# Quantising the FFN's weights inside the first five steps of a fused attention-and-FFN kernel

### What is the reference?

```python
def fp4_quant_dequant(x):
    xb = x.reshape(shape[:-1] + (shape[-1] // BLOCK, BLOCK))
    scale = jnp.maximum(jnp.max(jnp.abs(xb), axis=-1, keepdims=True) / 6.0, 1e-12)
    xn = xb / scale
    idx = jnp.searchsorted(_MID, jnp.abs(xn))
    return (_GRID[idx] * jnp.sign(xn) * scale).reshape(shape)

def fp4_linear(x, w):
    return jnp.einsum('bsk,nk->bsn', fp4_quant_dequant(x), fp4_quant_dequant(w))

q = (x @ Wq + bq) / sqrt(dk);  k = x @ Wk + bk;  v = x @ Wv + bv
ctx = softmax(causal(q @ k.T)) @ v
x = layernorm(x + ctx @ Wo + bo)
h = silu(fp4_linear(x, w_gate)) * fp4_linear(x, w_up)
out = layernorm(x + fp4_linear(h, w_down))
```

### Which lines change?

The setup is cut to what attention needs. The FFN weights come in three parts: FIRST and SECOND (two halves of gate and up) and DOWN. DVE does the nine operations of each part in steps 0 to 4, between the operations of the first tiles (the first five of FIRST still in the setup), and ACT makes the rounding constant with one `Abs` in the place of two operations of DVE. POOL no longer quantises weights. TensorE turns the weights at the ends of steps 2 and 4 and at the head of step 3; the split follows there. The copies and the spreading of biases in the attention setup go partly from DVE to ACT, and the loads are put in another order, with w_down loaded later, into the upper columns of probs. The quantising of one part and its place in the steps, from DVE's program in the order helpers, setup, head of step 3, behind the `exp_bias` of a step, and end of a step:

```diff
-            dve.wait_ge(ffn_loaded, 16 * 5)
-            w_scales(second, 1, -SIXTH / NUDGE, ALU.min)
-            w_scales(first, 0, -SIXTH / NUDGE, ALU.min)
-            w_div(first, 0)
-            w_magics(first, 0)
...
-            w_add(first, 0)
-            w_subtract(first, 0)
...
-            w_times_scale(first, 0)
-            w_scales(down, 0, SIXTH / NUDGE, ALU.max)
...
-            w_div(down, 0)
-            w_magics(down, 0)
...
-            w_add(down, 0)
-            w_subtract(down, 0)
-            w_times_scale(down, 0)
-            for n, (bank, hi, lo) in enumerate(w_banks):
-                dve.wait_ge(w_hi_set, n + 1)
-                dve.tensor_tensor(lo, bank, hi.bitcast(F32), ALU.subtract).then_inc(w_lo_set, 1)
+            def w_max(n):
+                dve.tensor_reduce(wamax[:, n % 2, :, :], w_blocks(w_raw[n]), AX.X, ALU.max,
+                                  apply_absolute_value=True).then_inc(w_quant[n], 1)
+            def w_scales(n, sixth, clamp):
+                dve.wait_ge(w_quant[n], W_MAX)
+                dve.tensor_scalar(wscale[:, n % 2, :, :], wamax[:, n % 2, :, :], sixth, 6e-12 * sixth,
+                                  ALU.mult, clamp).then_inc(w_quant[n], 1)
...
+                dve.reciprocal(winv[:, n % 2, :, :], wdiv[:, n % 2, :, :]).then_inc(w_quant[n], 1)
+            def w_times_inv(n):
+                dve.wait_ge(w_quant[n], W_INV)
+                dve.tensor_tensor(w_blocks(w_raw[n]), w_blocks(w_raw[n]), w_spread(winv, n),
+                                  ALU.mult).then_inc(w_quant[n], 1)
+            def w_magics(n):
+                dve.wait_ge(w_abs[n], 1)
+                dve.tensor_scalar(w_magic[n].bitcast(F32R), w_magic[n], 1.5 * SPREAD, None,
+                                  ALU.max).then_inc(w_quant[n], 1)
...
+            def w_rest(n):
+                bank, hi, lo = w_banks[n]
+                dve.wait_ge(w_hi_set, n + 1)
+                dve.tensor_tensor(lo, bank, hi.bitcast(F32), ALU.subtract).then_inc(w_lo_set, 1)
...
             rest_of_work(0, *first_work[1])
+            dve.wait_ge(first_loaded, 16 * 3)
+            w_max(FIRST)
+            w_scales(FIRST, -SIXTH / NUDGE, ALU.min)
...
             rest_of_work(0, *first_work[2])
+            w_times_inv(FIRST)
             rest_of_work(0, *first_work[3])
...
+                if t == 3:
+                    for item in range(FIRST_BANKS, GU_BANKS):
+                        w_rest(item)
...
+                if t == 0:
+                    w_magics(FIRST)
+                    w_add(FIRST)
+                elif t == 1:
+                    w_times_scale(FIRST)
+                elif t == 2:
+                    w_magics(SECOND)
+                    w_add(SECOND)
+                elif t == 3:
+                    wait(dve, down_loaded, 16)
+                    w_max(DOWN)
+                    w_scales(DOWN, SIXTH / NUDGE, ALU.max)
+                elif t == 4:
+                    w_magics(DOWN)
+                    w_add(DOWN)
...
+                if t == 0:
+                    w_subtract(FIRST)
+                    wait(dve, second_loaded, 16)
+                    w_max(SECOND)
+                    w_scales(SECOND, -SIXTH / NUDGE, ALU.min)
+                elif t == 1:
+                    w_times_inv(SECOND)
+                elif t == 2:
+                    for item in range(FIRST_BANKS):
+                        w_rest(item)
+                    w_subtract(SECOND)
+                    w_times_scale(SECOND)
+                elif t == 3:
+                    w_times_inv(DOWN)
+                elif t == 4:
+                    w_subtract(DOWN)
+                    w_times_scale(DOWN)
+                    for item in range(GU_BANKS, len(w_banks)):
+                        w_rest(item)
```

On TensorE (the setup, then the places in the steps: the head of steps 3 and 5, the ends of steps 2 and 4), then ACT, then POOL:

```diff
+            turn_w(0, raw_q)
+            turn_w(1, raw_k).then_inc(turned_w, 1)
+            do_work(0, *first_work[0])
...
+            do_work(0, *first_work[1])
...
+            do_work(0, *first_work[2])
+            pe.wait_ge(proj_lo_set, work_counted(0, *first_work[2]))
+            do_work(0, *first_work[3])
...
+                if t == 3:
+                    wait(pe, w_quant[SECOND], W_READY)
+                    for item in range(FIRST_BANKS, GU_BANKS):
+                        turn_gate_up(item)
+                    wait(pe, w_lo_set, GU_BANKS)
+                elif t == 5:
+                    wait(pe, w_lo_set, len(w_banks))
...
+                if t == 2:
+                    wait(pe, w_quant[FIRST], W_READY)
+                    for item in range(FIRST_BANKS):
+                        turn_gate_up(item)
+                elif t == 4:
+                    wait(pe, w_quant[DOWN], W_READY)
+                    for item in range(GU_BANKS, len(w_banks)):
+                        turn_down(item)
...
-            pe.wait_ge(w_lo_set, len(w_banks))
             for t in range(BATCH * TILES + LAG):
                 step(0, t, BATCH * TILES)
...
+            def w_hi(n):
+                bank, hi, _ = w_banks[n]
+                act.wait_ge(turned_ffn, n + 1)
+                act.activation(hi, bank, ACT.Copy).then_inc(w_hi_set, 1)
+            def w_size(n):
+                act.wait_ge(w_quant[n], W_TIMES_INV)
+                act.activation(w_magic[n], w_raw[n], ACT.Abs, scale=SPREAD).then_inc(w_abs[n], 1)
...
-            pool.tensor_tensor(blocks(up), blocks(up), spread(winv[:, 1, :], DW // BLOCK), ALU.mult).then_inc(up_quant, 1)
...
-            pool.tensor_tensor(blocks(up), blocks(up), spread(wscale[:, 1, :], DW // BLOCK), ALU.mult).then_inc(up_quant, 1)
```

More of the change, by code:

```diff
@@ L62, in groups @@
     return i // CHUNK + 1
[L66 to L73, removed]
+FIRST, SECOND, DOWN = range(3)
+W_MAX, W_SCALE, W_DIV, W_INV, W_TIMES_INV, W_MAGIC, W_ADDED, W_ROUNDED, W_READY = range(1, 10)
+A_BQ, A_QT, A_QBIAS, A_SHIFT, A_QK, A_COLUMN_HI, A_COLUMN, A_VO, A_VBIAS = range(1, 10)
+B_KT, B_BKB, B_QK_HI, B_VT, B_BVB, B_VO_HI = 1, 3, 4, 5, 7, 8
 GROUPS_BEFORE = [sum(groups(j) for j in range(i)) for i in range(TILES + 1)]
@@ L139, in program @@
         psO = ctx.enter_context(nc.psum_tensor("psO", [P, ROWS], F32))
-        w_loaded = sem("w_loaded")
-        ffn_loaded = sem("ffn_loaded")
-        consts_set = sem("consts_set")
-        prep = sem("prep")
-        prep_pe = sem("prep_pe")
-        up_quant = sem("up_quant")
+        qk_loaded = sem("qk_loaded")
+        vo_loaded = sem("vo_loaded")
+        first_loaded = sem("first_loaded")
+        second_loaded = sem("second_loaded")
+        down_loaded = sem("down_loaded")
+        consts_set = sem("consts_set")
+        turned_w = sem("turned_w")
+        made = sem("made")
+        attn_w = sem("attn_w")
+        attn_w_act = sem("attn_w_act")
+        w_quant = [sem(f"w_quant{n}") for n in range(3)]
+        w_abs = [sem(f"w_abs{n}") for n in range(3)]
+        turned_ffn = sem("turned_ffn")
         w_hi_set = sem("w_hi_set")
@@ L218, in program, with halves_of, w_blocks, w_spread @@
         raw_gu = ffn[:, :, :].rearrange("p a n -> p (a n)")
[L219 to L223, removed]
+        raw_d = probs[:, :, SEQ - INNER:SEQ]
+        def halves_of(row):
+            return row.rearrange("p (a n) -> p a n", a=KH)
+        w_raw = (halves_of(raw_gu[:, 0:DW]), halves_of(raw_gu[:, DW:FW]), raw_d)
+        spare = probs[:, :, SEQ - 2 * INNER:SEQ - INNER]
+        w_magic = hq[:, :, 0:INNER], spare, spare
+        wamax, wscale, wdiv, winv = (sb(n, [P, 2, KH, INNER // BLOCK]) for n in ("wamax", "wscale", "wdiv", "winv"))
+        def w_blocks(w):
+            return w.rearrange("p a (b k) -> p a b k", k=BLOCK)
+        def w_spread(small, n):
+            return small[:, n % 2, :, :].unsqueeze(3).broadcast_to([P, KH, INNER // BLOCK, BLOCK])
         def blocks_of(ap, n):
             return ap.rearrange("p (b k) -> p b k", k=n)
-        def setup_bank(n):
-            return psS[:, (n % SETUP_BANKS) * ROWS:(n % SETUP_BANKS + 1) * ROWS]
+        def score_bank(c):
+            return psS[:, c * ROWS:(c + 1) * ROWS]
         w_banks = []
-        for k in range(KH):
-            for c in range(-(-FFN_TILES // CHUNK)):
+        for c in range(-(-FFN_TILES // CHUNK)):
+            for k in range(KH):
                 lo, hi = c * CHUNK, min((c + 1) * CHUNK, FFN_TILES)
-                w_banks.append((setup_bank(len(w_banks))[:, 0:(hi - lo) * P],
+                w_banks.append((score_bank(1 + 2 * k)[:, 0:(hi - lo) * P],
                                 wgu_hi[:, k, lo * P:hi * P], wgu_lo[:, k, lo * P:hi * P]))
-        GU_BANKS = len(w_banks)
+        FIRST_BANKS, GU_BANKS = KH, len(w_banks)
         down_blocks = [(q, min(q + 2, KD - 1)) for q in range(0, KD - 1, 2)] + [(KD - 1, KD)]
@@ L242, in program @@
             rows = P if end < KD else ODD
-            w_banks.append((blocks_of(setup_bank(len(w_banks))[0:rows, 0:(end - q) * H], H),
+            w_banks.append((blocks_of(psB[0:rows, 0:(end - q) * H], H),
```

(219 more changed lines are left out.)

62 lines of the change are left out of this document (19 added, 43 removed).

### What did one profiled run look like?

How to read it: one execution, slowest core, us unless ns; L and a number is a source line. 1 busy time by engine, 2 the same in 40 slices (tenths; PEclk the granted TensorE clock), 3 DMA queues, 4 the chain that set the end, 5 groups by cost and what they waited for, 6 DMA issues and landing times.

```text
span 2128.1 us, 40102 instructions
## 1 busy us (share of the span) xinstructions
PE 2043.7 (96%) x14168; PEld 1923.4 (90%) x14168; DVE 1452.1 (68%) x3605; ACT 1365.7 (64%) x2757; POOL 1327.7 (62%) x1308
## 2 busy tenths in 40 slices
PE   4799999999999999999999999999999999999997
PEld 3699999999999999999989999999999999999986
DVE  7676667766677667766677666776667766776664
ACT  0566567666676657765577656776667765776653
POOL 3376558764686547765577654876568655676546
PEclk7899999999999999999999999999999999999998
DMA  2000000000000000000000000000000000000000
GB/s 80 12 17 14 21 23 29 22 22 12 22 27 25 22 8 26 25 26 19 22 26 26 12 22 22 26 26 22 12 22 26 26 22 9 26 26 22 12 12 24
DMA packets 59735, 47.80 MB, mean 22 GB/s; under 512 B 7633, under 2 KB 59282, under 8 KB 59538
## 3 DMA queue, kind: packets, MB, share of 16 engines
q1 hardware_dynamic: 59538, 45.25, 7.3%
HBM read 19.99 MB, written 16.78 MB: 17 GB/s over the span
## 4 chain that ended last, share of the span: by engine, by line
PE 80%; DVE 9%; ACT 5%; issue 3%; POOL 2%; DMA 0%; SPq 0%; ACTq 0%; POOLq 0%; DVEq 0%
PE psS L899 13%; PE psS L901 13%; PE psS L900 13%; PE psO L899 8%; PE psO L901 8%; PE psO L900 8%; PE psA L1039 3%; PE psA L1067 2%; PE psB L1039 2%; PE psC L899 2%; PE psC L900 1%; PE psC L901 1%; PE psS L1097 1%; ACT probs L580 1%; DVE pT_lo L760 1%
## 5 line engine op out<-in xcount | busy, mean ns | idle before, releaser
L580 ACT ACTIVATE probs<-psS,exp_bias 128x128 f32<-128x128 f32 (+15 forms) x128 | 149.7, 1170 | 368.9 <-DVE exp_bias L824 368.3
L899 PE MATMUL psS<-wgu_hi,xT_hi 128*128 128x352 f32 x1024 | 341.2, 333 | 4.9 <-ACT probs L580 4.2
L899 PE MATMUL psO<-v_hi,pT_hi 128*128 128x256 f32 x1088 | 323.3, 297 | 16.4 <-DVE pT_lo L760 16.4
L493 POOL TENSOR_TENSOR xv<-xv,xp 128x256 f32<-128x256 f32 x128 | 94.3, 736 | 382.1 <-DVE xp L777 382.1
L900 PE MATMUL psS<-wgu_lo,xT_hi 128*128 128x352 f32 x1024 | 330.3, 323 | 0.0
L901 PE MATMUL psS<-wgu_hi,xT_lo 128*128 128x352 f32 x1024 | 329.8, 322 | 0.0
L901 PE MATMUL psO<-v_hi,pT_lo 128*128 128x256 f32 x1088 | 307.3, 282 | 0.0
L900 PE MATMUL psO<-v_lo,pT_hi 128*128 128x256 f32 x1088 | 306.9, 282 | 0.0
L487 POOL TENSOR_TENSOR ffn<-ffn 128x704 f32<-128x704 f32 x128 | 217.8, 1701 | 126.5 <-DVE ffn L777 126.5
L465 POOL TENSOR_TENSOR ffn<-ffn,hinv 128x704 f32<-128x704 f32 x128 | 177.9, 1390 | 164.1 <-DVE hinv L881 161.6
L869 DVE TENSOR_TENSOR ffn<-ffn,psS 128x704 f32<-128x704 f32 x128 | 113.6, 888 | 201.5 <-PE psS L901 180.8
(11 more groups left out here) (159 smaller groups left out, 6211.7 us busy)
## 6 DMA issues: line engine op xcount, KB each, us to landing
y_in<-in_L_attn_y_all SPq DMA_DIRECT2D x32, 512.0 KB, 4.4
out<-x SPq DMA_DIRECT2D x128, 128.0 KB, 2.0
hT_x<-hT_hi SPq DMA_DIRECT2D x256, 32.0 KB, 1.8
nx<-in_L_ffn_w_down SPq DMA_DIRECT2D x1, 704.0 KB, 7.5
ffn<-in_L_ffn_w_gate SPq DMA_DIRECT2D x1, 640.0 KB, 5.1
ffn<-in_L_ffn_w_up SPq DMA_DIRECT2D x1, 640.0 KB, 6.3
probs<-in_L_attn_Wq SPq DMA_DIRECT2D x1, 256.0 KB
probs<-in_L_attn_Wk SPq DMA_DIRECT2D x1, 256.0 KB
```

The source lines that it names most:

```text
L493: pool.tensor_tensor(xv[:, :], xv[:, :], xp[:, :].bitcast(F32), ALU.add).then_inc(x_quant, 1)
L580: act.activation(probs[:, t % 2, 0:(i + 1) * P], psS[:, 0:(i + 1) * P], ACT.Exp, bias=exp_bias[:, t % 2:t % 2 + 1], accum_out=row_sum[:, t ...
L899: pe.matmul(dst, a_hi, b_hi, start=first, stop=False)
```

### How long did it take before?

| what | value |
|---|---|
| median of 3 runs | 2130.74 us (2128.32 to 2131.81) |
| profiled execution, its own time | 2129.84 us |
| span of the profiled execution | 2128.1 us |
| mean granted TensorE clock | 0.986 |
| busy PE, DVE, ACT, POOL | 96%, 68%, 64%, 62% |

### What was predicted before the run?

DVE was taken as the limit ahead of step 0, TensorE from step 5. Setup ending 34 us earlier, with 23 us exposed in steps 0 to 4 (67 us), put step 5 about 11 us earlier: 2119 us, range 2108 to 2127.

### What happened to the run time?

Run time stayed within half a per cent, up by 0.42%.

| | before | after |
|---|---|---|
| median, timed side by side | 2130.22 us (6 runs) | 2136.93 us (6 runs, 2135.85 to 2143.38) |
| ratio to before, 95% interval | | 1.0042 [1.0032, 1.0052] |
| profiled execution, its own time | 2129.84 us | 2136.99 us |
| span | 2128.1 us | 2135.2 us |
| busy PE, DVE, ACT, POOL (us) | 2043.7, 1452.1, 1365.7, 1327.7 | 2042.5, 1448.2, 1373.8, 1325.0 |

The kernel became slower. The engines do the same work as before; what moved is when it is done. Step 0 begins 38.7 us earlier and step 6 begins 6.9 us later. The spans differ by 7.1 us, so nearly the whole loss is made by the start of step 6.

A forecast was written before the change was run, and what follows sets the result against it.

The forecast's parts named there:

- The setup would end near 30 us: Setup, cut to attention's chain and the first five operations of FIRST: estimated to end near 30 us, 34 earlier.
- Steps 0 to 4 of the kernel before were put at 44.5 us: Kernel before, from TensorE's begin of step 0 at 64.0 us to step 5 at about 108.5: 44.5 us.
- About 32 us of DVE work come back: Steps 0 to 4: rest of FIRST, all of SECOND and DOWN, and nine splits return as about 32 us of DVE.
- 9 us fall into DVE's waits and 23 us are exposed: Steps 0 to 4: of the returning DVE work 9 us hidden in DVE's waits, 23 us exposed as TensorE waits.
- The place named as an example: Step 3: the 5.1 us in which TensorE waits for POOL's quantised tile, beside which DVE work could hide.
- POOL slows DVE: First tiles: POOL's quantising may still slow DVE, with 2 to 4 us allowed at the range's upper end.
- The way to no gain named beside it: Steps 3 and 5: TensorE's weight waits meet DVE's long operations, clock falls towards 0.5; steps 0 to 4 80 us, total 2132.

### Why was the prediction wrong?

The prediction was 2119 us in a range from 2108 to 2127, with a chance of 0.86 for faster. The kernel took 2136.93 us against 2130.22. The main cause: the weights' work, moved out of the setup, on balance hid behind nothing in steps 0 to 4. The start of step 0 came forward by 38.7 us, and steps 0 to 5 grew by 45.6 us, from 55.3 to 100.9. With the same work put back ahead of step 0, the rest of the change kept and four banks for the turns, it took 36.25 us and the kernel 2127.19 us, a ratio of 0.9993 where the change has 1.0042. With the work left between the tiles and only the four banks given back, steps 0 to 5 still grew by 37.3 us, as much as the work takes by itself. The other 8.3 of the 45.6 us came with the fewer banks, and they make most of the loss against the kernel before.

**The setup would end near 30 us: right, and better.** It ended at 25.3 us. Steps 0 to 4 of the kernel before were put at 44.5 us, counted from TensorE's first product to DVE's first operation of step 5; on TensorE alone they take 42.5 us, and nothing else hangs on that slip.

**About 32 us of DVE work come back: nearly right**, though the splits are ten and not nine. With nothing beside it, DVE was busy 32.5 us from the end of the setup to the start of step 0, last splits included, in a stretch of 36.25 us. What the estimate left out is that the stretch ends with turns and copies on other engines, 4.0 us in which the last weights are turned and split (57.51 to 61.55).

**9 us fall into DVE's waits and 23 us are exposed: the step that failed.** The idle time of DVE was read as room. But those waits are short, 0.2 to 2.3 us each in steps 0 to 4 before the change. Four of DVE's lines there, with the wait ahead of each in brackets:

```profile
68.62 0.69 DVE L715 TENSOR_TENSOR yT_lo<-psC,yT_hi 128x512 fp32r<-128x512 f32 x1 [1.01 <-ACT yT_hi L517]
71.60 0.69 DVE L715 TENSOR_TENSOR yT_lo<-psC,yT_hi 128x512 fp32r<-128x512 f32 x1 [1.12 <-ACT yT_hi L517]
...
77.85 0.75 DVE L719 SCALAR_TENSOR_TENSOR qT_lo<-psC,qbias,qT_hi 128x512 fp32r<-128x512 f32 x1 [1.32 <-ACT qT_hi L521]
...
83.71 0.42 DVE L785 TENSOR_TENSOR xT_lo<-psS,xT_hi 128x256 fp32r<-128x256 f32 x1 [1.98 <-ACT xT_hi L570]
```

The place named as an example, the 5.1 us in which TensorE waited for POOL at step 3, was not free either: DVE was busy for 3.2 of them. And the waits stand in one chain, in which TensorE, ACT and DVE each wait for the tile's next part, while DVE's operations run in the order of its program. An operation of 1.6 us, or several in a row, put into a wait of about 1 us makes the next operation of the tile late by the rest, and TensorE, ACT and then DVE itself wait again. This is read from the traces; no run put the operations at other places of a step. In the chain of waits of the kernel after, the weights' operations stand in one row with the tile's, and TensorE's wait for the exponentials' low part (`pT_lo`) grew from 1.7 to 13.4 us. With the nine operations on the down weights left out, which last 14.6 us there and about 10 us undisturbed, steps 0 to 5 became 15.1 us shorter: these operations cost all that they lasted.

**The turns of the weights were not priced at all.** In the kernel before they went through four banks of psS, partly while DVE quantised the next part. After the change the down weights go through psB alone, and each round of turn, copy and split ends before the next begins: 8.2 us at the end of step 4 with TensorE waiting. With four banks again that stretch took 4.0 us, steps 0 to 5 were 8.3 us shorter (3.0 of them behind the turns, at a higher granted clock) and the kernel took 2131.61 us, a ratio of 1.0014. That is most of the loss against the kernel before, but not the missing gain.

**POOL slows DVE: right, but more than the 2 to 4 us allowed for.** The same operations on the down weights, in the kernel with the work ahead of step 0, where POOL stands still (timeline of DVE):

```profile
46.52 1.62 DVE L690 TENSOR_TENSOR probs<-probs,winv 128x1408 f32<-128x1408 f32 x1
...
49.59 0.89 DVE L695 TENSOR_SCALAR probs<-probs 128x1408 fp32r<-128x1408 f32 x1 [0.24 <-ACT probs L559]
50.52 1.62 DVE L700 TENSOR_TENSOR probs<-probs 128x1408 f32<-128x1408 f32 x1
```

and in the changed kernel, with POOL working on the first tiles beside them:

```profile
79.27 2.72 DVE L699 TENSOR_TENSOR probs<-probs,winv 128x1408 f32<-128x1408 f32 x1
...
88.47 1.90 DVE L704 TENSOR_SCALAR probs<-probs 128x1408 fp32r<-128x1408 f32 x1
90.41 2.99 DVE L709 TENSOR_TENSOR probs<-probs 128x1408 f32<-128x1408 f32 x1
```

```profile
89.70 2.22 POOL L490 TENSOR_TENSOR ffn<-ffn 128x704 f32<-128x704 f32 x1
92.00 2.65 POOL L472 TENSOR_TENSOR hq<-ffn,hscale 128x704 f32<-128x704 f32 x1
```

These three are 1.1, 1.0 and 1.4 us longer, and the last multiplication by the scale took 2.69 in place of 1.62, together 4.5 us on the down weights alone. No run took POOL's work away here; that POOL is the cause is read from these lines, and from the 4.45 us that such an operation took beside POOL in the kernel before. The first operation of POOL shown took 2.22 us where its mean over the whole kernel is 1.71. The Trainium skill, "GPSIMD Engine Reference", section "Key points", says that POOL shares its SBUF interfaces with DVE and contends with DVE instructions that have two SBUF inputs or run in a 2-port mode; the trace agrees, with these 1.62 and 2.99 us.

A wait on ACT also grew: its `Abs` for the weights stands ahead of `v_hi` of the next tile in ACT's line. At step 4 ACT did the `Abs` at 82.02, then a table load of 1.28 us, and DVE stood idle 3.38 us until `v_hi` came. Without the down weights' quantising, and so without this `Abs`, DVE went on to that tile's `v_lo` with no idle time (at 85.30 in that run); how much of the 15.1 us is this wait's was not set apart.

**The way to no gain named beside it** was that TensorE's waits line up with DVE's long operations, the clock falls and steps 0 to 4 take 80 us. That is what happened, with 85.6 us: TensorE waited 8.5 and 7.4 us for the last operation on two parts of the weights. The clock fell too, to 0.74. Its price was not isolated: turns of the identity, put into these two waits to keep TensorE busy, raised it only in part of the down weights' turns, steps 0 to 5 became 2.0 us shorter, and the ratio of 1.0031 cannot be told from that of the change. By TensorE's busy time, 12.1 us longer in steps 0 to 4, of which some 3.8 are the turns, and 2.5 us in step 5, the clock is estimated at no more than 11 of the 45.6 us. So it is not the main part, though it may be as large as the loss against the kernel before.

### What carries over to other kernels?

Idle time of an engine is room for other work only if the next operation of the chain doesn't stand behind that work in the same line. Before work is moved from a setup into a pipeline's first steps, ask of each place what stands behind it and who waits for that; a wait of 1 us hides at most 1 us of a 1.6 us operation. Price also the handovers between engines, with the number of buffers that they have at the new place.

### What did the runs show of the hardware that was not expected?

The same products of the attention setup, 28 matmuls in one group, took 4.09 us in the profile of the changed kernel and 7.81 us in that of the kernel without the down weights' quantising, whose program is the same up to there. With the products behind it, which were slower too (4.09 in place of 2.86 us for the next twelve), that put its step 0 at 31.15 in place of 25.30 us, so for that run steps are counted from the start of step 0. The profile's granted clock reads 1.00 in both stretches. Such a change of the first 30 us from one execution to another may be part of why the repeated times of these kernels spread over up to 8 us; that was not tested.
